# 16-bit broadcasts of node-number parts, and the widened copy of x on another queue

### What is the reference?

```python
# layer 0: an edge network, maximum over the edges of a node
x_i, x_j = x[tgt], x[src]
h = relu(concatenate([x_i, x_j - x_i], axis=1) @ W + b)
x = layernorm(x + maximum(segment_max(h, tgt, N), 0))
# layer 1: five steps along the edges, summed with learned coefficients
deg = segment_sum(ones(E), col, N); D = where(isinf(deg ** -0.5), 0, deg ** -0.5)
tx, result = x, coeffs[0] * x
for k in range(1, 6):
    tx = segment_sum((D[row] * D[col])[:, None] * tx[col], row, N)
    result = result + coeffs[k] * tx
x = layernorm(x + result)
```

### Which lines change?

The high parts are stored, and so broadcast, as 16-bit floats (in the flag stage and in the placing stage). In the placing stage load and store of the widened copy are issued by ScalarE, in the midst of its work; SyncE issues the broadcasts alone. ScalarE's store follows the factor directly, and each load is issued after the other slot's store.

```diff
-    d.hi_rows = dram("hi_rows", [ET * P], FP32)
-    d.dst_hi_rows = dram("dst_hi_rows", [ET * P], FP32)
+    d.hi_rows = dram("hi_rows", [ET * P], FP16)
+    d.dst_hi_rows = dram("dst_hi_rows", [ET * P], FP16)
...
-                dve.tensor_scalar(hirow[:], hirow[:], ROUND, ROUND, ALU.add, ALU.subtract).then_inc(rows_ready, 1)
+                dve.tensor_scalar(hirow16[:], hirow[:], ROUND, ROUND, ALU.add, ALU.subtract).then_inc(rows_ready, 1)
...
-            hibc = isb("hibc_f", [P, 2, GPOS])
+            hibc = isb("hibc_f", [P, 2, GPOS], FP16)
...
-            hibc, srcbc = isb("hibc", [P, 2, GPOS]), isb("srcbc", [P, 2, GPOS])
+            hibc, srcbc = isb("hibc", [P, 2, GPOS], FP16), isb("srcbc", [P, 2, GPOS])
...
             @block.sync
...
                 for s in range(2):
                     rows(0, s)
-                sp.wait_ge(wide_blank, 1)
-                for s in range(2):
-                    widen(0, s)
                 with sp.Fori(0, LAST) as i:
                     for s in range(2):
                         rows(i + 1, s)
-                        widened(i, s)
-                        widen(i + 1, s)
-                for s in range(2):
-                    widened(LAST, s)
-                    widen(LAST + 1, s)
-                for s in range(2):
-                    widened(LAST + 1, s)
...
             @block.scalar
...
+                def widen(i, s):
+                    act.wait_ge(wide_stored[s], i * 32)
+                    cols = ds(i * (2 * KN) + s * KN, KN)
+                    node_dma(act, wide_in[s], lambda a, b: wide[a:b, s, :, 0:C], lambda a, b: by_column[0][a:b, cols, :])
+
+                def widened(i, s):
+                    act.wait_ge(wide_ready[s], i + 1)
+                    cols = ds(i * (2 * KN) + s * KN, KN)
+                    node_dma(act, wide_stored[s], lambda a, b: by_column[1][a:b, cols, :], lambda a, b: wide[a:b, s])
...
                     factor(i, s)
                     act.activation(rec[:, s, :, C:EXT], recs[:, ds(i * 4 + s * (ET // 2), 4), :], ACT.Copy
                                    ).then_inc(rec_ready[s], 1)
+                    widened(i, s)
...
                         rows(i + s, 1 - s)
                         low(1 - s, i + s)
                         records(i, s)
+                        if s:
+                            widen(i + 1, 0)
+                        else:
+                            widen(i, 1)
```

### Where does the old version spend its time?

How to read it: one execution, slowest core, us unless ns; L and a number is a source line. 1 busy time by engine, 2 the same in 40 slices (tenths; PEclk the granted TensorE clock), 3 DMA queues, 4 the chain that set the end, 5 groups by cost and what they waited for, 6 DMA issues and landing times. The chain is left out here.

```text
span 4655.8 us, 70841 instructions
## 1 busy us (share of the span) xinstructions
PE 2180.5 (47%) x10111; PEld 1345.1 (29%) x10111; DVE 2824.2 (61%) x12909; ACT 2013.0 (43%) x4945; POOL 2543.2 (55%) x2627
## 2 busy tenths in 40 slices
PE   6885554777777455655556555222223311111000
PEld 4664443444444233333333333111111100000000
DVE  6777778887788566556566565533344455555543
ACT  6886664565566333333334333244433311111332
POOL 4554443455555565555555555355455566666555
PEclk9998887899999776677766676555555555555555
DMA  2202222455555433333333333355644422222221
GB/s 100 73 19 63 82 82 54 142 164 160 160 164 163 112 87 89 83 84 90 85 89 92 84 87 84 71 144 142 150 121 127 116 53 50 50 52 51 58 57 44
DMA packets 775244, 439.41 MB, mean 94 GB/s; under 512 B 546657, under 2 KB 654120, under 8 KB 775085
## 3 DMA queue, kind: packets, MB, share of 16 engines
q1 hardware_dynamic: 505364, 237.54, 19.5%
q10 hardware_dynamic: 186902, 117.03, 8.7%
q0 software_dynamic: 82944, 84.52, 8.1%
HBM read 261.53 MB, written 179.97 MB: 95 GB/s over the span
## 5 line engine op out<-in xcount | busy, mean ns | idle before, releaser
L1078 POOL DMA_INDIRECT nd_M<-nd,at_M x400 | 392.8, 982 | 484.7 <-issue 464.4
L937 POOL DMA_INDIRECT rec<-rec_sb,pos x392 | 389.9, 995 | 326.0 <-issue 315.8
L1715 POOL DMA_INDIRECT out_x<-res_L,to_L x392 | 387.3, 988 | 282.2 <-issue 143.0
L1535 ACT ACTIVATE node_H<-node_H,mean,M2n 125x64 f32<-125x64 f32 x800 | 292.6, 429 | 448.2 <-issue 407.6
L1083 POOL DMA_INDIRECT pair_M<-x_ext,at_M x400 | 378.1, 945 | 121.9 <-issue 121.9
L1105 PE MATMUL back_M<-ident,sums_M 128*128 128x128 f32 x784 | 272.2, 447 | 367.7 <-issue 367.7
L855 PE MATMUL gps<-table,hiT 125*128 125x400 bf16 x1568 | 337.1, 363 | 176.3 <-DVE picked L789 131.1
L1105 PEld LDWEIGHTS back_M<-ident,sums_M 128*128 128x128 f32 x784 | 193.4, 303 | 461.9 <-issue 461.9
L1514 POOL DMA_INDIRECT rows_H<-x,at_H x200 | 189.0, 945 | 211.8 <-issue 160.8
L537 POOL DMA_INDIRECT rows_y<-in_x,at_y x196 | 187.7, 958 | 210.0 <-ACT edge_x L564 145.6
L1514 POOL DMA_INDIRECT rows_H<-tab,at_H x216 | 204.7, 948 | 170.2 <-issue 125.6
(11 more groups left out here) (301 smaller groups left out, 7272.4 us busy)
## 6 DMA issues: line engine op xcount, KB each, us to landing
tab<-far_sum_M ACTq DMA_DIRECT2D x196, 256.0 KB
hibc_f<-dst_hi_rows SPq DMA_DIRECT2D x98, 256.0 KB
hibc<-hi_rows SPq DMA_DIRECT2D x98, 256.0 KB
srcbc<-src_rows SPq DMA_DIRECT2D x98, 256.0 KB
x_ext<-wide SPq DMA_DIRECT2D x100, 231.0 KB
wide<-in_x SPq DMA_DIRECT2D x100, 224.0 KB
chunk_M<-in_x SPq DMA_DIRECT2D x100, 224.0 KB
node_H<-in_x ACTq DMA_DIRECT2D x100, 224.0 KB
```

Source lines behind the costliest of these rows:

```text
L937: pool.indirect_dma_start(out=d.rec, out_offset=bass.IndirectOffsetOnAxis(ap=pos[:, s, j:j + 1], axis=0), in_=rec[:, s, j, :], in_offset=N ...
L1078: pool.indirect_dma_start(out=nd[:, s, j, :], out_offset=None, in_=d.nd, in_offset=bass.IndirectOffsetOnAxis(ap=at[:, s, j, 0:1], axis=0), ...
L1535: last = act.activation(node[:, s, j], node[:, s, j], ACT.Identity, scale=k.M2n[:, col], bias=k.mean2[:, col])
L1715: pool.indirect_dma_start(out=d.out, out_offset=bass.IndirectOffsetOnAxis(ap=to[:, s, j:j + 1], axis=0), in_=res[:, s, j, :], in_offset=No ...
```

### What were the times without the change?

| what | value |
|---|---|
| time, median of 3 | 4686.66 us (4670.46 to 4700.38) |
| profiled execution, its own time | 4657.47 us |
| its span | 4655.8 us |
| flag stage, first to last use of its broadcasts | 391.4 to 776.8 us |
| placing stage, first broadcast to last store's issue | 824.2 to 1550.3 us |
| busy over the whole span | VectorE 61%, GpSimd 55%, TensorE 47%, ScalarE 43% |
| SyncE's queue, bytes | 237.54 MB |
| ScalarE's queue, bytes | 117.03 MB |

### Did it help?

Run time went up by 1.0%.

| what | before | after |
|---|---|---|
| time, median of 10 | 4680.36 us (4664.47 to 4700.38) | 4722.01 us (4704.90 to 4762.11) |
| ratio | | 1.010, 95% interval 1.0072 to 1.0127: slower, by about 1% |
| span of the profiled execution | 4655.8 us | 4716.7 us |
| flag stage, first to last `dist_f` | 391.4 to 776.8 us | 386.9 to 774.0 us |
| placing stage, first broadcast to last store's issue | 824.2 to 1550.3 us | 821.0 to 1598.3 us |

The flag stage is as long as it was (385.4 and 387.1 us). Up to its last store's issue the placing stage has grown by 51 us: 43 in its turns, 8.5 at its end. The 8.5 don't reach the next stage, which begins 32.1 us after the last `eq` before and 32.7 us after it now: SyncE, rid of the copy, issues the stage's one further store (`nd`, 1562.5 KB) among the last turns, at 1561.8 us, and no longer behind the last store of the copy, at 1551.0.

What follows compares the result with a forecast made beforehand. Late broadcasts behind SyncE's in-order queue were taken to bound the placing stage's 7.32 us turn; with ScalarE then setting about 6.6, 98 x 0.7 = 70 us less gave 4617 us, range 4550 to 4685.

Steps and rivals of the forecast that it cites:

- The broadcasts leave earlier and both waits for them vanish: Placing stage: broadcasts leave nearly a turn earlier; waits of 2.6 (ScalarE) and 1.4 us (VectorE) a turn almost vanish.
- ScalarE pays some 2.0 us a turn for four issues: Placing stage: ScalarE issues four transfers a turn, pairs at 1.49 and 0.54 us, going from 4.7 to 6.7 us.
- The way to a loss that was feared, ScalarE standing for stores or loads as SyncE had: Placing stage: a 2 us stall each turn makes 8.6 us, 4814 in all; slower by over 1% given 0.08.
- The flag stage stays: Flag stage: hardly anything waits for its broadcast there, so its time stays as it is.
- ScalarE sets a turn of 6.6 us: Placing stage: ScalarE's own work and issues set a turn of about 6.6 us, 98 x 0.7 = 70 us less.

### Why was the prediction wrong?

The forecast was 4617 us, 70 us less, with a range of 4550 to 4685; the kernel took 4722.01 us, about 42 more than before. Step by step:

- **The broadcasts leave earlier and both waits for them vanish: right.** Over the whole stage ScalarE's wait for them fell from 246.9 to 5.4 us and VectorE's from 129.0 to 0.3.
- **ScalarE pays some 2.0 us a turn for four issues: about right.** In the trace of the changed kernel it goes 2.27 us from its last record to the end of the load's issue: 0.87 for the store, 1.09 for the load, 0.24 between them, 0.07 ahead. The sum came out by luck: the two pairs had been taken at 1.49 and 0.54, and the errors cancel.
- **The way to a loss that was feared, ScalarE standing for stores or loads as SyncE had: it didn't set the turn.** The 0.24 us between the issues are all that it stands for stores, and it waited for loads 14.9 us in the whole stage, in four waits of the last turns.
- **The flag stage stays: right,** 387.1 us after 385.4.
- **ScalarE sets a turn of 6.6 us: this is the step that failed.** The sum took a turn as ScalarE's own time (4.7 us without the wait) and its issues, as if what it needs of TensorE would always be there. It was not: the turn is 7.71 us, made of about 4.45 us of work, 2.27 of issues and 1.03 of waits for TensorE's signals. That wait had been put at nothing without a reason.

The main cause is that last wait. While GpSimd sends a turn's four scatters, signals of TensorE reach the other engines up to 7.6 us after the end that the trace gives the matmul. Before the change 23% of the signals that could be paired were late, by about 1.2 us in the median, and in 260 us of the stage only 0.2 us of waits ended with one. With the change 54% were late, by about 3.1 us in the median, and ScalarE and VectorE waited for them. With the scatters moved out of the loop and all else of the change kept, no signal was late and the turn fell from 7.71 to 6.71 us, about the sum that had been forecast for the change. So about 1.0 us in each of 98 turns, more than the whole expected gain of 0.7, went to TensorE's late signals. The scatters cost the old order too: moved out of its loop, they gave back 0.48 us a turn (7.27 to 6.79), part of it as shorter waits for the broadcasts (ScalarE's from 2.6 to 2.3 us a turn).

Why the change makes more of the signals late, and later, is not shown. It is not that more of them fall under the scatters: 446 of 577 matmuls with a signal ended 2 to 6 us after the first scatter of a turn before, 304 of 577 after. What the traces do show is that the slack went. Without scatters in the loop VectorE picks from a matmul's result 4.6 us after the matmul's end in the old order, where it stood for broadcasts, and 1.0 us after it in the new one. A delay of 1 to 3 us that nobody noticed there has to be waited for here; this link is argued, not tested.

Most of what makes it a loss, and not only no gain, is where the issues stand. ScalarE issues store and load just ahead of its copy of the running table, which TensorE waits for. Moved behind that copy, the issues cost far less: the ratio to before was 1.0024 instead of 1.010, and the turn 7.33 us, against 7.27 before. With the store and load of the widened x on SyncE again, in the new order and without any issue by ScalarE, the time was that of before (ratio 1.001), though ScalarE waited 51.7 us for broadcasts in the stage instead of 246.9, and VectorE 62.3 instead of 129.0: what the earlier broadcasts gave went to TensorE's signals again, with 49.6 us of ScalarE's waits in 260 us ended by them, as many as in the changed kernel.

The other half of the change worked as meant: the 16-bit numbers alone gave a ratio of 0.9962 (0.9939 to 0.9985).

The Trainium skill says in its page Perfetto Trace Analysis, section "Tensor Engine Instruction (MATMUL, LD_WEIGHTS)", that the end shown for TensorE is an estimate and that its semaphore is raised only when PSUM has acknowledged the writes. The trace agrees that the shown end can't be taken for the signal: the matmuls of two tiles had ended at 1046.52 us, and VectorE went on with them at 1052.24 and 1053.76. But the estimate itself is not what is late: without scatters in the loop end and signal were at most 0.02 us apart. The Trainium skill says in its page DMA: Bandwidth & Descriptors, section "Issuing engines are not separate DMA queues", that issuing from several engines saves issue time and no more. The traces agree as far as they go: with the same bytes to move in a turn, two queues moved 139 GB/s in the changed kernel, and one queue 145 with the 16-bit numbers alone. What moved to ScalarE is the issue time, 2.27 us of its turn.

Open is how the scatters hold the signals back. Taking them out of the loop also took their bytes out, 4.60 of the 36.05 MB that the changed kernel moved in 260 us. Cutting the bytes of that store and load to an eighth made a turn longer (7.97 us), so the amount of bytes alone doesn't explain it; why that kernel is slower still than the changed one was not found out.

### What carries over to other kernels?

A wait that goes away hands the turn to the next limit, and that limit has to be read with the new timing: add up what the waiting engine needs of the others, not its own work alone. Look for waits named "remote" (a semaphore's update ended them, and no instruction that raises it ended near) on semaphores that TensorE raises; where GpSimd runs indirect transfers in the same loop, find out in the trace how late TensorE's signals come and what hangs on them, before shortening anything else. Moving the transfers away is a test and not yet a remedy: with the scatters in a stage of their own the changed kernel took 5172.71 us in its one run. Put DMA issues on a computing engine behind the result that others wait for, not ahead of it.

### What was not expected of the hardware?

That TensorE's signals come late under GpSimd's indirect transfers, in this loop by up to 7.6 us, and on time (within 0.02 us) once those are gone. The trace of the kernel before had a sign of it in another stage: in the flag stage, where GpSimd gathers, the waits view (390 to 770 us) shows

```profile
ACT hiT_f L556 <- remote: 104.6, 37, 3.0
DVE chosen L486 <- remote: 67.9, 37, 6.1
```

Here, too, only matmuls raise the semaphore waited for. Whether the gathers are the cause there was not tried.
